# FFN and output weights loaded earlier, into memory of their own, and their ternary forms made on other engines at other times

### What is the reference?

```python
h = patches @ W.T + b                              # 640 x 512
h = h + attn(layernorm(h), wq, wk, wv, wo)         # causal within 10 patches, 16 half-heads, two softmaxes subtracted
h = h + ffn(layernorm(h), w_fc, w_proj)

def ternarize_weight(w):
    abs_mean = jnp.maximum(jnp.mean(jnp.abs(w)), 1e-05)
    thr = 0.7 * abs_mean
    q = jnp.where(w > thr, 1, jnp.where(w < -thr, -1, 0))
    return q * abs_mean

def ffn(x, w_fc, w_proj):                          # 1280 x 512 and 512 x 1280
    h = jnp.square(jax.nn.relu(x @ ternarize_weight(w_fc).T))
    return h @ ternarize_weight(w_proj).T
```

### What does the change do?

The FC weights get memory of their own (the space of `qt` and what follows it) and come in four slices between the last three pieces of the fused weights; the proj weights overlay the first five pieces once these are folded, in two loads; the output weights overlay pieces 5 and up when nine are folded. The biases are copied out of `mt`, so that `qproj` can take its place. During the fold ScalarE takes sign and absolute value of FC, and DVE the sum. Pool then makes three FC slices and DVE one during the projections, Pool all low parts of the output weights and three proj slices during attention and two after it, DVE five proj slices during the first FFN product. There ScalarE squares `rel` itself for `gh`, with three buffers of `rel` in place of two.

```diff
+FC_POOL = (0, 1, 2)
+FC_DVE = (3,)
+PROJ_POOL = {4: 0, 6: 1, 8: 2}
+PROJ_POOL_LATE = (3, 4)
+PROJ_DVE = {3: 5, 7: 6, 9: 7, 12: 8, 15: 9}
...
@@ sync
             for f in range(1, NPC):
+                if f == 5:
+                    sp.dma_start(lamt[:, :, :, :], lam.partition_broadcast(P)).then_inc(ld_lam, 16)
+                if f >= 7:
+                    for k in ((0, 1), (2,), (3,))[f - 7]:
+                        sp.dma_start(fc_raw[:, k, :], w_fc[:, k, :]).then_inc(ld_fc[k], 16)
                 sp.dma_start(wqkv_s[:, f, :, :], wqkv[f]).then_inc(ld_qkv[f], 16)
-            sp.dma_start(lamt[:, :, :, :], lam.partition_broadcast(P)).then_inc(ld_lam, 16)
-            sp.wait_ge(fold_mm, NPC // 2)
-            sp.dma_start(fc_raw[:, :, :], w_fc).then_inc(ld_fc, 16)
-            sp.wait_ge(fold_mm, NPC)
-            sp.dma_start(proj_raw[:, :, :], w_proj).then_inc(ld_proj, 16)
-            sp.wait_ge(q_ev, 2 * NPAIR)
-            sp.wait_ge(*evacuated(n_second - 1))
+            sp.wait_ge(fold_mm, 5)
+            sp.dma_start(proj_raw[:, 0:5, :], w_proj[:, 0:5, :]).then_inc(ld_proj[0], 16)
+            sp.dma_start(proj_raw[:, 5:, :], w_proj[:, 5:, :]).then_inc(ld_proj[1], 16)
+            sp.wait_ge(fold_mm, 9)
             sp.dma_start(wo_s[:, :, :], wo).then_inc(ld_wo, 16)
@@ gpsimd
+            pool.wait_ge(thr_rdy, 1)
+            for k in FC_POOL:
+                pool.wait_ge(fabs_rdy, k + 1)
+                link(pool.tensor_scalar(fc_raw[:, k, :], fc_raw[:, k, :], thr[:, 0:1], None, ALU.is_gt))
+                pool.tensor_tensor(qfc[:, k, :], fc_raw[:, k, :], qfc[:, k, :], ALU.mult).then_inc(qfc_pool_rdy, 1)
             for g in range(NG):
                 combine(g)
-                if g == 7:
-                    wo_lo(0)
-            pool.wait_ge(thr_rdy, 1)
+                if 3 <= g < 3 + KD:
+                    wo_lo(g - 3)
+                if g == 4:
+                    pool.wait_ge(thr_rdy, 2)
+                if g in PROJ_POOL:
+                    proj_side(PROJ_POOL[g])
+                if g - 1 in PROJ_POOL:
+                    proj_sign(PROJ_POOL[g - 1])
             for b in range(2):
                 pool.wait_ge(rms_rdy, b + 1)
                 for T in range(*BATCHES[b]):
                     normalize(T)
-            for k in range(2, KD):
-                link(pool.tensor_scalar(fc_raw[:, k, :], fc_raw[:, k, :], thr[:, 0:1], None, ALU.is_gt))
-                pool.tensor_tensor(qfc[:, k, :], fc_raw[:, k, :], qfc[:, k, :], ALU.mult).then_inc(qfc_pool_rdy, 1)
+            for c in PROJ_POOL_LATE:
+                proj_side(c)
+                proj_sign(c)
@@ scalar
             def abs_fc(k):
-                act.activation(fc_raw[:, k, :], fc_raw[:, k, :], ACT.Abs, accum_out=part[:, 0, k:k + 1]).then_inc(abs_rdy, 1)
+                act.wait_ge(fsum_rdy, k + 1)
+                act.activation(fc_raw[:, k, :], fc_raw[:, k, :], ACT.Abs).then_inc(fabs_rdy, 1)
...
-                if f == 8:
-                    sign_fc(0)
+                if f >= 2:
+                    (sign_fc if f % 2 == 0 else abs_fc)(f // 2 - 1)
...
+            for u in range(3, n_first):
+                evacuate(u, u + 1)
+                if is_q(u):
+                    sign_abs_proj(u // 2 - 2)
+            sign_abs_proj(6)
+            sign_abs_proj(7)
...
             def g_hi(k):
-                act.wait_ge(squ_rdy, k + 1)
-                act.activation(gh[:, c, t0 * P:t1 * P], squ[k % 2][:, 0:(t1 - t0) * P], ACT.Copy).then_inc(gh_rdy, 1)
+                act.wait_ge(rel_rdy, k + 1)
+                act.activation(gh[:, c, t0 * P:t1 * P], rel[k % 3][:, 0:(t1 - t0) * P], ACT.Square).then_inc(gh_rdy, 1)
...
-                if g in (1, 3, 6):
-                    sign_fc({1: 1, 3: 2, 6: 3}[g])
-                if g in (0, 2, 5, 7):
-                    abs_fc({0: 0, 2: 1, 5: 2, 7: 3}[g])
-                if g == 8:
-                    act.wait_ge(ring_mm, n_uses)
-                    wo_hi(0)
-                    wo_hi(1)
+                if 2 <= g < 2 + KD:
+                    wo_hi(g - 2)
+                if g < 2:
+                    sign_abs_proj(g + 8)
...
@@ vector
+            def sum_fc(k):
+                dve.wait_ge(ld_fc[k], 16)
+                dve.tensor_reduce(part[:, 0, k:k + 1], fc_raw[:, k, :], AX.X, ALU.add,
+                                  apply_absolute_value=True).then_inc(fsum_rdy, 1)
...
             for f in range(NPC - 1):
                 m_lo(f)
+                if 1 <= f < 1 + KD:
+                    sum_fc(f - 1)
+                if f == KD:
+                    dve.wait_ge(fsum_rdy, KD)
+                    dve.tensor_reduce(psm[:, 0:1], part[:, 0, 0:KD], AX.X, ALU.add).then_inc(ab_rdy, 1)
+                if f == 6:
+                    threshold(0, abs_acc[0])
...
-            evacuate(8, 14)
+            evacuate(8, 12)
+            for k in FC_DVE:
+                ternary_fc(k)
+            evacuate(12, 14)
...
-            threshold(0, abs_acc[0])
-            wo_lo(1)
-            wo_lo(2)
             rms_factors(0)
             sum_squares(3)
             sum_squares(4)
-            wo_lo(3)
...
-            ternary_fc(0)
-            ternary_fc(1)
             o_lo(3)
...
-                if 3 <= k < 3 + HC:
-                    ternary_proj(k - 3)
+                if k in PROJ_DVE:
+                    ternary_proj(PROJ_DVE[k])
```

More of the change, by code:

```diff
@@ L121, in audio_block @@
         rk = at("rk", [P, NT], F32, region(24))
+        bias = at("bias", [P, QKV // P], F32, region(80))
         nx = at("nx", [P, 2, BATCH_G, NHP, RMSW], F32, region(1536))
@@ L143, in audio_block @@
         ra = region(4 * KD * QKV)
+        piece_bytes = 4 * KD * PIECE
         wqkv_s = at("wqkv_s", [P, NPC, KD, PIECE], F32, ra)
-        fc_raw = at("fc_raw", [P, KD, HID], F32, ra)
-        proj_raw = at("proj_raw", [P, HC, D], F32, ra + 4 * KD * HID)
+        proj_raw = at("proj_raw", [P, HC, D], F32, ra)
+        wo_s = at("wo_s", [P, KD, D], F32, ra + 5 * piece_bytes)
+        wo_l = at("wo_l", [P, KD, D], F32R, ra + 5 * piece_bytes)
+        wo_h = [at(f"wo_h{k}", [P, D], F32R, ra + 7 * piece_bytes + 4 * k * D) for k in range(KD)]
         ffn_tile = 4 * max(t1 - t0 for t0, t1 in FFN_TILES) * P
-        rqd = region(35840 + 4 * ffn_tile)
+        rqd = region(35840 + 5 * ffn_tile)
         qt = at("qt", [P, NPAIR, TOKG], F32, rqd)
+        fc_raw = at("fc_raw", [P, KD, HID], F32, rqd + 21504)
         zth = at("zth", [P, KD, TOK], F16, rqd)
@@ L155, in audio_block @@
         gl = at("gl", [P, HC, TOK], F16, rqd + 23040)
-        rel = [at(f"rel{i}", [P, 384], F32, rqd + 35840 + 1536 * i) for i in range(2)]
-        squ = [at(f"squ{i}", [P, 384], F32, rqd + 38912 + 1536 * i) for i in range(2)]
+        rel = [at(f"rel{i}", [P, 384], F32, rqd + 35840 + 1536 * i) for i in range(3)]
+        squ = [at(f"squ{i}", [P, 384], F32, rqd + 40448 + 1536 * i) for i in range(2)]
         rkt = region(4 * NPAIR * TOKG)
@@ L169, in audio_block @@
         mt = at("mt", [P, QKV // P, FW], F32, rm)
[L170 to L174, removed]
+        rmm = region(max(8 * QKV, 4 * NHP * TOKG))
         mh = at("mh", [P, QKV], F32R, rmm)
@@ L177, in audio_block @@
         ot = at("ot", [P, NHP, TOKG], F32R, rmm)
-        qproj = at("qproj", [P, HC, D], F16, rmm + 4 * NHP * TOKG)
+        qproj = at("qproj", [P, HC, D], F16, rm)
         qfc = at("qfc", [P, KD, HID], F16, region(2 * KD * HID))
@@ L215, in audio_block @@
         pj_acc = (bank[3], bank[4])
-        abs_acc = (bank[7][:, 0:1], bank[3][:, 0:1])
+        abs_acc = (bank[7][:, 0:1], bank[2][:, 0:1])
         ld_x, ld_wpos, ld_wcol = sem("ld_x"), sem("ld_wpos"), sem("ld_wcol")
@@ L221, in audio_block @@
         ld_qkv = [sem(f"ld_qkv{f}") for f in range(NPC)]
-        ld_fc, ld_proj = sem("ld_fc"), sem("ld_proj")
+        ld_fc = [sem(f"ld_fc{k}") for k in range(KD)]
+        ld_proj = [sem(f"ld_proj{i}") for i in range(2)]
         st_out = [sem(f"st_out{i}") for i in range(2)]
@@ L229, in audio_block @@
         h_mm, h_ev = sem("h_mm"), sem("h_ev")
-        fold_mm, mt_rdy = sem("fold_mm"), sem("mt_rdy")
+        fold_mm, mt_rdy, bias_rdy = sem("fold_mm"), sem("mt_rdy"), sem("bias_rdy")
         tr_mm, mh_rdy, ml_rdy = sem("tr_mm"), sem("mh_rdy"), sem("ml_rdy")
@@ L240, in audio_block @@
                                                        sem("on2_rdy"))
-        woh_rdy, wol_rdy, wol_dve_rdy = sem("woh_rdy"), sem("wol_rdy"), sem("wol_dve_rdy")
+        woh_rdy, wol_rdy = sem("woh_rdy"), sem("wol_rdy")
         otl_rdy = sem("otl_rdy")
@@ L246, in audio_block @@
         lsum_rdy, lexp_rdy = sem("lsum_rdy"), sem("lexp_rdy")
+        fsum_rdy, fabs_rdy = sem("fsum_rdy"), sem("fabs_rdy")
         abs_rdy, ab_rdy, ab_mm = sem("abs_rdy"), sem("ab_rdy"), sem("ab_mm")
         thr_rdy = sem("thr_rdy")
-        qfc_rdy, qfc_pool_rdy, qproj_rdy = sem("qfc_rdy"), sem("qfc_pool_rdy"), sem("qproj_rdy")
```

(104 more changed lines are left out.)

12 lines of the change are left out of this document (removed).

### Where does the old version spend its time?

The page is one execution under the profiler, slowest core; times in us unless marked ns, Lnnn a source line. Parts: engine busy times, 40 slices in busy tenths (PEclk is TensorE's granted clock), DMA queues, the critical chain, the costliest instruction groups (busy, mean ns, idle before and its releaser), DMA issues.

```text
span 168.9 us, 3370 instructions
## 1 busy us (share of the span) xinstructions
PE 147.6 (87%) x1319; PEld 112.9 (67%) x1319; DVE 121.6 (72%) x244; ACT 87.3 (52%) x195; POOL 61.3 (36%) x78
## 2 busy tenths in 40 slices
PE   1999999999999889987776989298999497999993
PEld 1659999988788767776654867286565375544472
DVE  0159866356889998999999999953879999821121
ACT  3102343744089678768975993374896555500000
POOL 6700000000004434467353899930557566400000
PEclk9999999999999999999999999759999999999999
DMA  5999778285000007000000000000000000011111
GB/s 186 233 386 414 294 267 349 58 359 210 5 4 0 4 2 252 0 4 4 0 2 2 0 4 0 0 0 0 0 4 2 0 0 0 4 62 62 62 62 62
DMA packets 3471, 14.18 MB, mean 84 GB/s; under 512 B 512, under 2 KB 768, under 8 KB 3072
## 3 DMA queue, kind: packets, MB, share of 16 engines
q1 hardware_dynamic: 3456, 13.98, 22.7%
HBM read 12.67 MB, written 1.31 MB: 83 GB/s over the span
## 4 chain that ended last, share of the span: by engine, by line
PE 46%; DVE 44%; ACT 4%; issue 3%; DMA 2%; POOL 1%; DVEq 0%; POOLq 0%; ACTq 0%
PE bank L873 29%; PE o_ps L873 14%; DVE gl L844 5%; DVE e L694 4%; DVE mx L691 4%; DVE qproj L686 4%; DVE ssum L699 3%; DVE otl L742 3%; DVE qfc L686 2%; DVE ms L707 2%; DVE bnst L758 2%; DVE wo_l L733 2%; DMA wpos<-w_pos 2%; DVE lshift L770 2%; DVE lx L763 2%
## 5 line engine op out<-in xcount | busy, mean ns | idle before, releaser
L364 POOL TENSOR_TENSOR e<-e,ratio 128x256 f32<-128x256 f32 x11 | 6.7, 613 | 59.1 <-DVE ratio L701 59.0
L873 PE MATMUL bank<-zth,qfc 128*128 128x256 f16 (+2 forms) x84 | 22.3, 294 | 4.2 <-DVE ztl L751 2.1
L399 POOL TENSOR_TENSOR squ<-rel 128x384 f32<-128x384 f32 (+1 forms) x20 | 17.8, 892 | 18.0 <-ACT rel L582 11.2
L873 PE MATMUL bank<-ztl,qfc 128*128 128x256 f16 (+2 forms) x84 | 22.3, 293 | 0.0
L873 PE MATMUL o_ps<-qproj,gh 128*128 128x512 f16 (+1 forms) x60 | 19.6, 343 | 0.0
L873 PE MATMUL o_ps<-qproj,gl 128*128 128x512 f16 (+1 forms) x60 | 19.5, 344 | 0.0
L873 PE MATMUL bank<-wc,wqkv_s 128*128 128x129 f32 x160 | 19.3, 274 | 0.0
L873 PEld LDWEIGHTS bank<-wc,wqkv_s 128*128 128x128 f32 x160 | 18.7, 191 | 0.6 <-issue 0.5
L844 DVE TENSOR_TENSOR gl<-squ,gh 128x384 f16<-128x384 f32 (+1 forms) x20 | 16.6, 832 | 2.5 <-ACT gh L526 2.5
L866 DVE SCALAR_TENSOR_TENSOR orow<-o_ps,sout,h 128x512 f32<-128x512 f32 (+1 forms) x6 | 4.0, 661 | 14.6 <-PE o_ps L873 14.6
L873 PEld LDWEIGHTS bank<-zth,qfc 128*128 128x128 f16 x84 | 8.3, 99 | 9.0 <-ACT rel L582 3.7
(11 more groups left out here) (151 smaller groups left out, 354.1 us busy)
## 6 DMA issues: line engine op xcount, KB each, us to landing
wqkv_s<-wqkv SPq DMA_DIRECT2D x10, 512.0 KB, 10.2
fc_raw<-w_fc SPq DMA_DIRECT2D x1, 2560.0 KB, 9.6
proj_raw<-w_proj SPq DMA_DIRECT2D x1, 2560.0 KB, 11.1
wo_s<-wo SPq DMA_DIRECT2D x1, 1024.0 KB, 4.8
out<-orow SPq DMA_DIRECT2D x4, 256.0 KB, 2.0
pt<-xT SPq DMA_DIRECT2D x1, 320.0 KB, 3.2
wpos<-w_pos SPq DMA_DIRECT2D x1, 258.0 KB, 2.7
wcol<-w_col SPq DMA_DIRECT2D x1, 256.0 KB, 3.5
```

The lines of the kernel that those rows point to most:

```text
L364: link(pool.tensor_tensor(eg[:, NHP:, :], eg[:, NHP:, :], ratio[:, g % 3, :].unsqueeze(2).to_broadcast([P, NHP, GP]), ALU.mult))
L399: pool.tensor_tensor(squ[k % 2][:, 0:n_tok], r_, r_, ALU.mult).then_inc(squ_rdy, 1)
L873: return pe.matmul(o, l, r, start=start, stop=stop, skip_group_check=True)
```

### What were the times without the change?

| stage | us from the start | PE busy | DVE busy | ACT busy | POOL busy | granted PE clock |
|---|---|---|---|---|---|---|
| fold | 11.6 to 35.0 | 23.40 | 15.91 | 9.53 | 0.00 | 1.00 |
| projections | 35.0 to 48.0 | 12.63 | 9.35 | 4.36 | 0.00 | 1.00 |
| attention, first half | 48.0 to 66.0 | 16.85 | 16.69 | 14.89 | 6.74 | 1.00 |
| attention, second half | 66.0 to 82.0 | 14.46 | 15.38 | 12.82 | 7.93 | 1.00 |
| normalization | 82.0 to 94.0 | 8.14 | 11.79 | 9.02 | 5.84 | 1.00 |
| output product | 94.0 to 105.5 | 10.89 | 11.26 | 8.29 | 11.42 | 1.00 |
| second layer norm | 105.5 to 117.0 | 7.94 | 6.80 | 5.91 | 5.50 | 0.70 |
| first FFN product | 117.0 to 144.6 | 23.56 | 25.41 | 18.90 | 16.38 | 1.00 |
| second FFN product | 144.6 to 168.9 | 21.61 | 6.90 | 1.52 | 1.46 | 1.00 |

### What did the forecast say?

The prediction took PE to pace the fold, and mostly DVE the chain from 48 to 117 us and the first FFN product's end. Gains of 11.4 us less losses of 8 us gave 3.4 us less: 166 us, range 160.5 to 171.5.

### What happened to the run time?

Slower: a run takes 1.7% more time than it did.

The kernel became slower: 173.41 us against 170.99 us (medians of 20 runs each), a ratio of 1.0174 with a 95% interval of 1.013 to 1.0219.

What follows compares the result with a forecast made beforehand.

Steps and rivals of the forecast that it cites:

- Output product and second layer norm: Without DVE's ternary FC forms z comes in time; PE's 3.41 us wait and the half clock go: about 6.4 us gained.
- First FFN product: Five of ten proj forms of 0.66 us leave DVE and gh stops waiting for Pool: about 4 us gained.
- Fold: ScalarE's absolute value of the first FC slice waits for DVE's sum, coming five us late: 4 us lost.
- Projections: Before attention, DVE's FC slice and ScalarE's proj slices cost 1.5 us.
- Attention: Pool's 12 us more work beside DVE costs 2.5 us.
- Normalization: After attention, DVE loses three output-weight subtractions; about 1 us gained, since the next sum of squares waits for ScalarE.
- The way to slower that the forecast itself named: Pool's work stretches DVE's attention chain by 8 us, the fold loses 6: 174 us; chance of slower 0.15.

### Why was the prediction wrong?

The forecast was 166 us, 3.4 us less than before; the profile shows 3.6 us more. Of these 7.0 us, 3.9 lie in the projections and 3.25 in the normalization; the other terms cancel to within 0.2 us. The main cause of the slowdown is Pool's new work. Without Pool's three FC slices in the projections and three proj slices in attention the changed kernel took 164.29 us, a ratio of 0.959 to the kernel before, where the complete change stands at 1.017; without ScalarE's sign and absolute-value passes in the fold and the projections it stood at 0.997.

- **Output product and second layer norm: right.** The forecast took 6.4 us from PE's wait for z and the low clock behind it. The stretch from the first matmul of the output product to the first FFN matmul went from 23.77 to 16.46 us, 7.31 us less, and all six variants show 16.46 to 16.49 us.
- **First FFN product: right.** 4 us were forecast, 3.42 us measured (28.66 to 25.24 us).
- **Fold: right in part, too high.** The forecast charged 4 us because ScalarE's first absolute value of the FC weights waits for DVE's sum. It waited 3.25 us, and the sum took 1.48 us (estimate 1.6). From the first to the last copy of `mt` the fold lost only 1.85 us; with the start, whose share was not explained, 3.17 us. Without ScalarE's passes it gave back 1.1 us in one kernel and 0.26 us in another: DVE's four sums also hold PE, at a small matmul over them (0.36 and 1.19 us of wait), and this the forecast had not counted.
- **Projections: the step that failed.** The forecast let them "pay 1.5 us for DVE's FC slice and ScalarE's proj slices" and put Pool's FC slices there at nothing, without a reason. They lost 5.42 us, from the last copy of `mt` to the first maximum of attention. Pool's FC slices run through this whole stretch, and DVE's operations that meet them are drawn out, against their length with Pool's slices left out: `neglam` (one element per partition) from 0.15 to 2.56 us, `diag` from 0.68 to 2.15 us, the copy of the biases from 0.17 to 1.32 us, the FC slice from 1.54 to 2.94 us. With Pool's slices left out the stretch fell by 2.88 us, with ScalarE's proj slices left out by 0.02 us, since the chain over DVE then still held it. The other 2.54 us are the term of 1.5 us, sized too low: with Pool's slices out, the chain of waits runs over ScalarE and not over DVE's FC slice. The eight query evacuations stand 1.80 us further apart in all, with proj slices between them, and the first comes 1.06 us later, behind ScalarE's last FC pass. No run left out both Pool's and ScalarE's work, so this share rests on the chain alone.
- **Attention: right in size.** 2.5 us were forecast for Pool's work beside DVE, 3.48 us measured. In the four profiles of variants that keep Pool's proj slices, all with a clock of 1.00 in this stretch (0.95 in that of the change), the loss is 2.3 to 2.4 us (34.79 to 34.87 us); without Pool's FC and proj slices together 0.5 us are left.
- **Normalization: wrong sign.** 1 us was forecast as a gain, from the subtractions of the output weights that leave DVE. Instead the stretch grew by 2.25 us. A proj slice of 1.57 us on Pool went ahead of the combination of group 9 (the last but one of attention), PE waited 3.11 us for that, and it then ran at the lower clock. Of the 2.25 us about 2 us depend on how long the low clock lasted: after the same wait the kernel without Pool's FC slices and the two without ScalarE's proj slices, with a granted share of 0.88, took 13.8 to 14.0 us, and the one without only ScalarE's FC passes, at 0.67, took 15.74 us. With Pool's proj slices left out the stretch took 12.42 us, 1.3 us less than before, and so the gain that the forecast named is there once Pool is out of the way.

The way to slower that the forecast itself named was Pool's work stretching DVE's chain in attention by 8 us and a fold that loses 6 us, 174 us in all. The mechanism is what happened, but in the projections; attention lost 2.3 to 3.5 us and the fold 1.85 us, so that 174 us lies so near the measured 173.41 us is luck. The mechanism was sized from a subtraction that took 1.07 us beside Pool and 0.60 us alone, and the second figure was not one for DVE alone. That subtraction began at 87.32 us in the kernel before, just ahead of Pool's multiplication at 87.39 us, kept its own length, and the multiplication took 1.55 us where the one before it took 1.08 us. So the wait of either engine was not a share of its own length; it hung on which began first.

### What carries over to other kernels?

An engine that is idle in the profile is not free if its work holds another engine: before work is moved to Pool, list the short DVE operations on the chain in that stretch that have two inputs in SBUF or copy within it, and charge each with what is left of the Pool instruction that it meets, not with a share of its own length. (Operations with an input in PSUM, and sums over one SBUF input, kept their length here.) A helper's slice also stands in front of that engine's own small task on the critical path, so keep long instructions away from the place where the main chain passes through it. Where one engine's work is left out and nothing moves, look for a second chain beside it before calling that work free. Moving work off a stretch was priced nearly right here; the stretch that received it was not, because it was read as idle engines and not as a chain.

### What did the runs show of the hardware?

A DVE instruction on one element per partition took 2.56 us beside a Pool instruction of 2.62 us and 0.15 us without it, and it ended 0.03 us after Pool's. Pool's comparison of 1280 elements per partition took 3.53 us, and 4.75 us where DVE's FC slice stood ahead of it; that slice took 2.94 us, of which 1.59 us beside Pool's product and 1.35 us behind it, so each seems to have waited for the other in turn. DVE operations with an input in PSUM kept their length: the key evacuation took 0.58 to 0.59 us beside Pool and without it, the last maximum 0.68 us beside a Pool comparison. So did a sum over one SBUF input: 0.67 us at 83.70 us, beside Pool's subtraction of 83.38 to 84.65 us.

After nearly the same wait of PE for group 9 the clock was granted differently: 0.68 from the last maximum to the output product in the changed kernel, 0.88 in the variant without Pool's FC slices. The four transposes behind the wait took 1.11 and 0.96 us there, and 0.66 us, at full speed, in the variant without ScalarE's FC passes, where only the matmuls behind them became slow. The Trainium skill, page "TensorE: Matmul & The Clock Gate", section "Part 1: The HAM clock gate", describes a clock that falls to half after an idle stretch; the fall behind the 3.11 us, 1.11 us in place of 0.66 us for four transposes in the changed kernel, agrees with it.
